# Graph layer 1 in chunks of two, two and one edge tiles, the ReLU half of its first product made transposed in PSUM

## Chip, cores and metric

One core of one Trainium2 chip. The metric is device time in microseconds (us) of one execution of the whole program; a lower time is better. The kernel before takes 2054.31 us (median of 3 runs, 2052.67 to 2055.02).

## What is computed

Two graph layers over 2500 nodes of 256 features and 80000 edges sorted by destination, each with a residual and a layer norm. Layer 0 sums relation-weighted messages. Layer 1, the one that the change touches, is, cut to what matters:

```python
ei = concat([x[src], edge_attr], axis=-1)           # 256 + 64 features per edge
core = maximum(ei @ W1 + b1, 0.0) @ W2 + b2
gate = sigmoid(ei @ Wg + bg)
agg = segment_sum(gate * core, dst)
out = layernorm(agg + x)                            # and x + out, normed again
```

## The kernel before

Edges come in tiles of 128 and groups of five tiles (`GROUP`): 625 tiles, 125 groups. Layer 0 ends with a table in HBM (`h_table`, 512 numbers per node): x @ [W1 | Wg] for the node part, with the biases b1 and bg added. Layer 1 then needs, for an edge, only the gathered table row plus the edge's 64 features times [W1 | Wg].

Layer 1 (`layer1` on each engine) is written as ticks, one tile per tick, ten ticks in the body of a loop over pairs of groups. No scheduler stands behind it: each engine runs its own list in the written order, and `tile_at(k, i, lag)` says which tile a step of tick k handles. For a tile t the steps are:

- POOL (L379) gathers 128 rows of the table into `rows`, a ring of ten tiles; a slot is free when the message of tile t-10 is made.
- SP loads the source numbers (L315) and the edge features (L319) one group at a time, two groups deep. ACT copies them into a reduced float type (L515, `edge_r`, upper half of the partitions the part kept, lower half the rest, which DVE subtracts out at L1072), so that one product covers both parts.
- PE, `edge_products` (L768, L769): edge features as weights, [W1 | Wg] as 512 moving columns, once with the kept part of the weights' values (`we_hi`) and once with the rest (`we_lo`), into `bank[0]` or `bank[1]`.
- DVE (L1126) adds the gathered rows to all 512 columns and writes them back to `rows`.
- PE (L778) turns the 256 columns of the ReLU half by two transpositions of 128x128 into `bank[2]` or `bank[3]`.
- ACT: sigmoid of the gate half (L550); ReLU of the turned half into `h_hi` (L556), in the reduced type. DVE (L1133) makes `h_lo`, what the reduced type lost.
- PE (L789 to L794): the bias row b2 and six products of 256 columns with W2, into `bank[4]` or `bank[5]`.
- DVE (L1142): gate times core, into `msg`.
- Once per group PE adds the five messages by destination (`sums`, L742 and L746, with a one-hot matrix that DVE makes at L912), ACT keeps the result (L541), PE folds and turns it (L756, `turn`), DVE adds it to the running sums (L1115).

In a tick PE's list is: transpositions of tile t-1, edge products of tile t+1, second product of tile t-3, then the group's sums or fold if due.

Of the kernel before, what the change touches and what calls it, by code (L numbers as in the profile page):

```python
# [5 lines left out]
F32 = mybir.dt.float32  # L6
# [7 lines left out]
GROUP = 5  # L14
RING0 = 5
# [9 lines left out]
def build(nc, x, xT, src, dst, etype, edge_T, basis, comp, loop_w, bias0,  # L25
# [8 lines left out]
    PAIRS = G // 2  # L34
    NWIN = 2 * -(-N // (2 * WIN))
# [12 lines left out]
    with ctx:  # L48
# [83 lines left out]
        h_hi = sb("h_hi", [P, GROUP, D], F32R)  # L132
        h_lo = sb("h_lo", [P, GROUP, D], F32R)
# [122 lines left out]
        def ticks(eng, tick):  # L256


            for i in range(2):
                for k in range(2 * GROUP):  # L260
                    tick(k, i)
            with eng.Fori(2, PAIRS) as i:
                for k in range(2 * GROUP):
                    tick(k, i)
            for k in range(3 * GROUP + 3):
                tick(k, PAIRS)

        def tile_at(k, i, lag):


            if static(i) and not 0 <= 2 * GROUP * i + k - lag < TILES:
                return None
            return 2 * GROUP * i + (k - lag), (k - lag) % (2 * GROUP), (k - lag) % GROUP, (k - lag) % 2

        def group_at(k, i, lag):


            at = tile_at(k, i, lag)
            if at is None or (k - lag) % GROUP:
                return None  # L280
            return 2 * i + (k - lag) // GROUP, ((k - lag) // GROUP) % 2
# [66 lines left out]
        def _(pool):  # L348
# [22 lines left out]
            def gather_row(k, i, lag):  # L371
                t, ten, five, _ = tile_at(k, i, lag)
                if at := group_at(k, i, lag):
                    pool.wait_ge(src1_in[at[1]], 16 * (i + (k - lag) // (2 * GROUP) + 1))
                    settle(pool)
                if not (static(t) and t < 2 * GROUP):
                    pool.wait_ge(msg_ready, t - (2 * GROUP - 1))
                    settle(pool)
                pool.indirect_dma_start(  # L379
                    out=rows[:, ten, :], out_offset=None, in_=h_table,  # L380
                    in_offset=bass.IndirectOffsetOnAxis(ap=src_slot[:, ten // GROUP, five:five + 1], axis=0)
                ).then_inc(row_in[ten], 16)

            def tick(k, i):
                if tile_at(k, i, -GROUP):
                    gather_row(k, i, -GROUP)

            for t in range(GROUP):
                gather_row(t, 0, 0)
            ticks(pool, tick)  # L390
# [19 lines left out]
        def _(act):  # L410
# [98 lines left out]
            def split_hi(g, q, i):  # L509


                act.wait_ge(edge_in[q], 32 * (i + 1))
                if not (static(g) and g < 2):
                    act.wait_ge(z_ready, GROUP * (g - 1))
                act.activation(edge_r[:, q, :], edge_f[:, q, :], ACT.Copy).then_inc(edge_hi, 1)  # L515
# [19 lines left out]
            def layer1(windows):  # L535
# [7 lines left out]
                def tick(k, i):  # L543
                    at = group_at(k, i, -GROUP)
                    if at and not (static(at[0]) and at[0] < 2):
                        split_hi(*at, i + (k + GROUP) // (2 * GROUP))
                    if at := tile_at(k, i, 1):
                        t, ten, _, _ = at
                        act.wait_ge(pre_ready, t + 1)
                        act.activation(rows[:, ten, D:2 * D], rows[:, ten, D:2 * D], ACT.Sigmoid).then_inc(gate_ready, 1)  # L550
                    if at := tile_at(k, i, 1):
                        t, _, five, two = at
                        act.wait_ge(turned, t + 1)
                        if not (static(t) and t < GROUP):
                            act.wait_ge(core_ready, t - (GROUP - 1))
                        act.activation(h_hi[:, five, :], bank[2 + two][:, 0:D], ACT.Relu).then_inc(hi_ready, 1)  # L556
                    if windows == 1:
                        if at := group_at(k, i, 13):
                            keep(at[0])
                    elif at := group_at(k, i, 11):  # L560
# [6 lines left out]
                    if windows == 1 and static(i) and i == PAIRS:  # L567
                        for b, when in ((0, 5), (1, 8)):
# [3 lines left out]
                        if k == 13:  # L572
                            deviation(0, 0)
# [35 lines left out]
        def _(pe):  # L609
# [123 lines left out]
            def layer1(windows):  # L733
# [26 lines left out]
                def edge_products(k, i, lag):  # L760

                    t, ten, five, two = tile_at(k, i, lag)
                    if at := group_at(k, i, lag):
                        pe.wait_ge(edge_split, 2 * (at[0] + 1))
                    if not (static(t) and t < 2):
                        pe.wait_ge(pre_ready, t - 1)
                    lhs = edge_r[:, ten // GROUP, five * P:(five + 1) * P]
# [3 lines left out]
                def tick(k, i):  # L771
                    if at := tile_at(k, i, 1):
                        t, ten, _, two = at
                        pe.wait_ge(pre_ready, t + 1)
                        if not (static(t) and t < 2):
                            pe.wait_ge(lo_ready, t - 1)
# [3 lines left out]
                        last.then_inc(turned, 1)  # L780
                    if tile_at(k, i, -1):
                        edge_products(k, i, -1)
                    if at := tile_at(k, i, 3):
                        t, _, five, two = at
                        pe.wait_ge(lo_ready, t + 1)
                        if not (static(t) and t < 2):
                            pe.wait_ge(msg_ready, t - 1)
                        to = bank[4 + two][:, 0:D]
                        pe.matmul(to, ones_r[:, :], b2_r[:, :], start=True, stop=False)  # L789
                        for c in range(C):  # L790
                            part = slice(c * P, (c + 1) * P)
                            pe.matmul(to, h_hi[:, five, part], w2_hi[:, c, :], start=False, stop=False)  # L792
                            pe.matmul(to, h_hi[:, five, part], w2_lo[:, c, :], start=False, stop=False)  # L793
                            last = pe.matmul(to, h_lo[:, five, part], w2_hi[:, c, :], start=False, stop=(c == C - 1))  # L794
                        last.then_inc(core_ready, 1)
                    if windows == 1 and (at := group_at(k, i, 11)):
# [3 lines left out]
                    if windows > 1 and (at := group_at(k, i, 11)):  # L800
                        g, q = at
                        pe.wait_ge(msg_ready, GROUP * (g + 1))
# [437 lines left out]
```

## Time and profile before

| | before |
|---|---|
| median of 3 runs | 2054.31 us (2052.67 to 2055.02) |
| the profiled execution's own time | 2050.35 us |
| its span, first to last instruction | 2048.4 us |
| PE matmul busy | 1677.3 us (82%) |
| PE weight load busy | 1495.5 us (73%) |
| DVE busy | 1402.6 us (68%) |
| POOL busy | 1229.0 us (60%) |
| ACT busy | 629.8 us (31%) |
| DMA | 152 GB/s over the span |

The shares are means over two stages that differ: layer 0 fills about the first 830 us, layer 1 the stretch from about 860 to 1990 us, and a tail of final norms the rest. A record of a matmul is pipelined, so its duration is longer than the step to the next one; the chain of waits gives the time that each instruction holds the path.

### The profile page before, as it was taken

What the parts mean: (1) busy time and instruction counts of PE and PEld (TensorE: products, weight loads), DVE (VectorE), ACT (ScalarE), POOL (GpSimd) and SP (SyncE); (2) the same over time, 40 slices, a digit from 0 to 9 for tenths busy, and PEclk for the clock granted to TensorE, in tenths of its full rate; (3) what the DMA queues carried; (4) which work ended last, traced back from release to release, by engine and by line L of the source; (5) the groups of instructions that cost most, each with busy time, mean ns of one, the idle gap of its engine ahead of it and who ended that gap; (6) DMA issues with size and microseconds to landing.
All of it is one profiled execution on the core that took longest, in us unless ns stands there. A gap on an engine that the chain in (4) does not pass through costs nothing.

```text
span 2048.4 us, 44272 instructions
## 1 busy us (share of the span) xinstructions
PE 1677.3 (82%) x12561; PEld 1495.5 (73%) x12561; DVE 1402.6 (68%) x3397; ACT 629.8 (31%) x1617; POOL 1229.0 (60%) x1272
## 2 busy tenths in 40 slices
PE   4676776776676676799999959999996999999991
PEld 3565665666655565599999959999995999989980
DVE  5434444344344334599999959999995999989976
ACT  3000000000000000354555524544552455544453
POOL 7777777777777776355555535555553555555533
PEclk8788888887798888899999989999998999999995
DMA  5344444444444343566666656666665666666631
GB/s 155 106 121 114 122 122 116 119 124 115 113 123 123 110 122 112 150 192 188 186 186 188 190 150 188 188 189 186 187 186 162 183 189 185 188 186 188 186 106 50
DMA packets 160310, 312.11 MB, mean 152 GB/s; under 512 B 66178, under 2 KB 81497, under 8 KB 160253
## 3 DMA queue, kind: packets, MB, share of 16 engines
q0 software_dynamic: 80000, 245.84, 41.9%
q1 hardware_dynamic: 63967, 49.97, 9.0%
q10 hardware_dynamic: 16286, 15.69, 2.7%
q8 instruction: 18, 0.29, 0.1%
q14 instruction: 39, 0.32, 0.0%
HBM read 298.58 MB, written 12.80 MB: 152 GB/s over the span
## 4 chain that ended last, share of the span: by engine, by line
PE 53%; POOL 27%; issue 10%; DMA 4%; DVE 2%; SPq 2%; POOLq 0%; ACT 0%; DVEq 0%; ACTq 0%
POOL x_rows L361 27%; PE bank L778 7%; PE bank L768 7%; PE bank L792 7%; PE bank L769 7%; PE bank L793 7%; PE bank L794 7%; PE bank L789 4%; PE bank L742 3%; PE bank L756 2%; SPq L315 2%; DMA edge_f<-in_edge_T 1%; PE bank L671 1%; DMA rows<-node_table,src_slot 1%; DMA x_rows<-in_x,src_slot 1%
## 5 line engine op out<-in xcount | busy, mean ns | idle before, releaser
L379 POOL DMA_INDIRECT rows<-node_table,src_slot x625 | 590.4, 945 | 572.3 <-DVE msg L1142 292.5
L361 POOL DMA_INDIRECT x_rows<-in_x,src_slot x625 | 615.6, 985 | 192.8 <-issue 188.6
L671 PE MATMUL bank<-whot,x_rows 128*128 128x128 f32 x2500 | 408.8, 335 | 253.8 <-DMA x_rows<-in_x,src_slot 227.9
L671 PEld LDWEIGHTS bank<-whot,x_rows 128*128 128x128 f32 x2500 | 386.8, 245 | 294.6 <-issue 172.4
L1126 DVE TENSOR_TENSOR rows<-bank,rows 128x512 f32<-128x512 f32 x625 | 431.9, 691 | 71.6 <-PE bank L769 50.7
L556 ACT ACTIVATE h_hi<-bank 128x256 fp32r<-128x256 f32 x625 | 239.7, 384 | 523.9 <-PE bank L778 513.8
L792 PE MATMUL bank<-w_hi,h_hi 128*128 128x256 f32 x1250 | 351.2, 281 | 0.0
L793 PE MATMUL bank<-w_lo,h_hi 128*128 128x256 f32 x1250 | 348.6, 279 | 0.0
L794 PE MATMUL bank<-w_hi,h_lo 128*128 128x256 f32 x1250 | 347.6, 278 | 0.0
L768 PE MATMUL bank<-we_hi,edge_r 128*128 128x512 f32 x625 | 303.7, 486 | 4.2 <-DVE edge_r L1072 4.2
L778 PE MATMUL bank<-ident,rows 128*128 128x128 f32 x1250 | 251.1, 283 | 49.7 <-DVE h_lo L1133 44.6
L954 DVE TENSOR_TENSOR sumT<-sumT,bank 128x256 f32 x125 | 52.8, 422 | 346.1 <-PE bank L671 329.4
L1133 DVE SCALAR_TENSOR_TENSOR h_lo<-bank,h_hi 128x256 fp32r<-128x256 f32 x625 | 259.9, 416 | 6.3
L550 ACT ACTIVATE rows<-rows 128x256 f32<-128x256 f32 x625 | 256.0, 410 | 9.4 <-DVE rows L1126 8.5
L1142 DVE TENSOR_TENSOR msg<-rows,bank 128x256 f32<-128x256 f32 x625 | 256.3, 410 | 2.3 <-PE bank L794 2.2
L792 PEld LDWEIGHTS bank<-w_hi,h_hi 128*128 128x128 f32 x1250 | 235.4, 188 | 27.5
L769 PE MATMUL bank<-we_lo,edge_r 128*128 128x512 f32 x625 | 249.3, 399 | 0.0
L793 PEld LDWEIGHTS bank<-w_lo,h_hi 128*128 128x128 f32 x1250 | 236.0, 189 | 0.0
L794 PEld LDWEIGHTS bank<-w_hi,h_lo 128*128 128x128 f32 x1250 | 235.5, 188 | 0.0
L778 PEld LDWEIGHTS bank<-ident,rows 128*128 128x128 f32 x1250 | 150.3, 149 | 63.6 <-DVE rows L1126 52.2
L789 PE MATMUL bank<-b_r,ones_r 128*128 128x256 f32 x625 | 177.6, 284 | 0.0
L1072 DVE TENSOR_TENSOR edge_r<-edge_f,edge_r 64x320 fp32r<-64x320 f32 x250 | 122.2, 489 | 62.0 <-ACT edge_r L515 54.6
(100 smaller groups left out, 1630.8 us busy)
## 6 DMA issues: line engine op xcount, KB each, us to landing
edge_f<-in_edge_T SPq DMA_DIRECT2D x250, 160.0 KB, 3.4
x_rows<-in_x,src_slot POOLq DMA_INDIRECT x625, 2.8
rows<-node_table,src_slot POOLq DMA_INDIRECT x625, 3.5
node_table<-table_s ACTq DMA_DIRECT2D x20, 250.0 KB
src_slot<-in_src SPq DMA_DIRECT2D x250, 2.5 KB, 1.8
xT_s<-in_xT ACTq DMA_DIRECT2D x20, 125.0 KB
x_rows<-x_s ACTq DMA_DIRECT2D x20, 125.0 KB
x_beta_rows<-xb_s ACTq DMA_DIRECT2D x20, 125.0 KB
```

Source lines behind the costliest of these rows:

```text
L361: pool.indirect_dma_start(out=x_rows[:, q * GROUP + j, :], out_offset=None, in_=x, in_offset=bass.IndirectOffsetOnAxis(ap=src_slot[:, q, j ...
L379: pool.indirect_dma_start(out=rows[:, ten, :], out_offset=None, in_=h_table, in_offset=bass.IndirectOffsetOnAxis(ap=src_slot[:, ten // GRO ...
L671: last = pe.matmul(bank[5 + slot][:, c * NB * WIN:(c + 1) * NB * WIN], x_rows[:, q * GROUP + j, c * P:(c + 1) * P], whot[:, slot, j, :, :] ...
L768: pe.matmul(bank[two][:, :], lhs, we_hi[:, :], start=True, stop=False)
L769: pe.matmul(bank[two][:, :], lhs, we_lo[:, :], start=False, stop=True).then_inc(z_ready, 1)
L778: last = pe.transpose(bank[2 + two][:, c * P:(c + 1) * P], rows[:, ten, c * P:(c + 1) * P], ident[:, :])
L789: pe.matmul(to, ones_r[:, :], b2_r[:, :], start=True, stop=False)
L792: pe.matmul(to, h_hi[:, five, part], w2_hi[:, c, :], start=False, stop=False)
L793: pe.matmul(to, h_hi[:, five, part], w2_lo[:, c, :], start=False, stop=False)
L794: last = pe.matmul(to, h_lo[:, five, part], w2_hi[:, c, :], start=False, stop=(c == C - 1))
L1126: dve.tensor_tensor(rows[:, ten, :], bank[two][:, :], rows[:, ten, :], ALU.add).then_inc(pre_ready, 1)
L1133: dve.scalar_tensor_tensor(out=h_lo[:, five, :], in0=bank[2 + two][:, 0:D], scalar=0.0, in1=h_hi[:, five, :].bitcast(F32), op0=ALU.max, op ...
```

## The change

Layer 1 works in chunks: a group of five tiles is two tiles, two tiles, one tile (`CHUNKS`), six chunks per pair of groups (`PER`), and a tick is a chunk. PE makes the ReLU half of the first product transposed at once: pieces of [W1] are the weights, and the edges of the chunk the moving columns. The gathered rows' ReLU half is added in the same PSUM bank by accumulating transpositions (`turn_rows`, `start=False`). The gate half is made as before, with edges as weights, into a bank of its own. DVE then adds rows to the gate half alone, and DVE and ACT treat two tiles per instruction. POOL waits for a free slot per chunk. The waits of PE change: `turn_rows` waits for the gathers themselves (`row_in`), the edge products for `lo_ready` and `pre_ready` of the chunk before.

```diff
+CHUNKS = ((0, 2), (2, 2), (4, 1))
...
-        h_hi = sb("h_hi", [P, GROUP, D], F32R)
-        h_lo = sb("h_lo", [P, GROUP, D], F32R)
+        h_hi = sb("h_hi", [P, 2, C, 2 * P], F32R)
+        h_lo = sb("h_lo", [P, 2, C, 2 * P], F32R)
...
+            def gather_rows(q, g, i):
+                pool.wait_ge(src1_in[q], 16 * (i + 1))
+                settle(pool)
+                for part, (five, width) in enumerate(CHUNKS):
+                    if not (static(g) and g < 2):
+                        pool.wait_ge(msg_ready, PER * i + (PER // 2 * q + part) - (PER - 1))
+                        settle(pool)
+                    for j in range(five, five + width):
+                        pool.indirect_dma_start(
...
 # ACT
+                    if at := chunk_at(k, i, 0):
+                        act.wait_ge(turned, u + 1)
+                        if not (static(u) and u < 2):
+                            act.wait_ge(core_ready, u - 1)
+                        act.activation(h_hi[:, six % 2, :, 0:width * P], pre_turned(six), ACT.Relu).then_inc(hi_ready, 1)
...
+                        act.wait_ge(pre_ready, u + 1)
+                        gates = rows[:, ten:ten + width, D:2 * D]
+                        act.activation(gates, gates, ACT.Sigmoid).then_inc(gate_ready, 1)
...
 # PE, edge_products
-                    pe.matmul(bank[two][:, :], lhs, we_hi[:, :], start=True, stop=False)
-                    pe.matmul(bank[two][:, :], lhs, we_lo[:, :], start=False, stop=True).then_inc(z_ready, 1)
+                    if not (static(u) and u < 2):
+                        pe.wait_ge(lo_ready, u - 1)
+                        pe.wait_ge(pre_ready, u - 1)
+                    edges = edge_r[:, q, five * P:(five + width) * P]
+                    for c in range(C):
+                        for part in (we_hi, we_lo):
+                            pe.matmul(bank[six % 2][:, c * 2 * P:(c * 2 + width) * P], part[:, c * P:(c + 1) * P], edges,
+                                      start=(c == 0 and part is we_hi), stop=False, skip_group_check=True)
+                    for j in range(width):
+                        lhs = edge_r[:, q, (five + j) * P:(five + j + 1) * P]
+                        to = bank[2 + six % 2][:, j * D:(j + 1) * D]
+                        pe.matmul(to, lhs, we_hi[:, D:2 * D], start=True, stop=False)
+                        last = pe.matmul(to, lhs, we_lo[:, D:2 * D], start=False, stop=True)
+                    last.then_inc(z_ready, 1)
+
+                def turn_rows(u, six, it):
+                    _, _, ten, width = tiles_of(six)
+                    for j in range(width):
+                        pe.wait_ge(row_in[ten + j], 16 * (it + 1))
                         for c in range(C):
-                            last = pe.transpose(bank[2 + two][:, c * P:(c + 1) * P],
-                                                rows[:, ten, c * P:(c + 1) * P], ident[:, :])
+                            at = (c * 2 + j) * P
+                            last = pe.matmul(bank[six % 2][:, at:at + P], rows[:, ten + j, c * P:(c + 1) * P], ident[:, :],
+                                             is_transpose=True, start=False, stop=(j == width - 1 and c == C - 1),
+                                             skip_group_check=True)
+                    last.then_inc(turned, 1)
...
+                def tick(k, i):
+                    if at := chunk_at(k, i, 0):
+                        turn_rows(*at)
+                    if chunk_at(k, i, -1):
+                        edge_products(k, i, -1)
+                    if at := chunk_at(k, i, 1):
+                        second_product(at[0], at[1])
+                    if windows == 1 and (at := group_at(k, i, 2, 2)):
                         g, q = at
-                        pe.wait_ge(msg_ready, GROUP * (g + 1))
+                        pe.wait_ge(msg_ready, PER // 2 * (g + 1))
                         sums(q, q, g)
...
 # DVE
-                        dve.tensor_tensor(rows[:, ten, :], bank[two][:, :], rows[:, ten, :], ALU.add).then_inc(pre_ready, 1)
+                        gates = rows[:, ten:ten + width, D:2 * D]
+                        dve.tensor_tensor(gates, by_edge(2, six), gates, ALU.add).then_inc(pre_ready, 1)
```

How PE's list reads, in the unrolled second round of layer 1. `rows` are the gathered rows, `edge_r` the edges, `we` the edge part of [W1 | Wg], `h` the ReLU half, `w` W2; the last two numbers are partitions and moving columns of the output. Before, one tick of one tile:

```order
L778 MATMUL bank<-ident,rows 128x128 [waits lo_ready,pre_ready]
L778 MATMUL bank<-ident,rows 128x128
L768 MATMUL bank<-we_hi,edge_r 128x512 [waits pre_ready]
L769 MATMUL bank<-we_lo,edge_r 128x512
L789 MATMUL bank<-b_r,ones_r 128x256 [waits msg_ready,lo_ready]
L792 MATMUL bank<-w_hi,h_hi 128x256
L793 MATMUL bank<-w_lo,h_hi 128x256
L794 MATMUL bank<-w_hi,h_lo 128x256
L792 MATMUL bank<-w_hi,h_hi 128x256
L793 MATMUL bank<-w_lo,h_hi 128x256
L794 MATMUL bank<-w_hi,h_lo 128x256
```

And now, the head of the second tick of a group: transpositions of a chunk of two, then the edge products of the chunk of one.

```order
L798 MATMUL bank<-ident,rows 128x128 [waits row_in2]
L798 MATMUL bank<-ident,rows 128x128
L798 MATMUL bank<-ident,rows 128x128 [waits row_in3]
L798 MATMUL bank<-ident,rows 128x128
L782 MATMUL bank<-edge_r,we_hi 128x128 [waits pre_ready,lo_ready]
L782 MATMUL bank<-edge_r,we_lo 128x128
L782 MATMUL bank<-edge_r,we_hi 128x128
L782 MATMUL bank<-edge_r,we_lo 128x128
L787 MATMUL bank<-we_hi,edge_r 128x256
L788 MATMUL bank<-we_lo,edge_r 128x256
L811 MATMUL bank<-b_r,ones_r 128x256 [waits msg_ready,lo_ready]
```

Two products of 512 columns for the tile have become four of 128 (turned) and two of 256 (gate); in a chunk of two they become four and four of 256 columns for two tiles. The transpositions keep their number and size, two per tile, and stand in runs of four, four and two.

DVE's list in the same round, before, a tick with nothing of the group's in it and the next:

```order
L1126 TENSOR_TENSOR rows<-bank,rows 128x512 [waits z_ready,row_in8]
L1133 SCALAR_TENSOR_TENSOR h_lo<-bank,h_hi 128x256 [waits hi_ready]
L1142 TENSOR_TENSOR msg<-rows,bank 128x256 [waits core_ready,gate_ready]
L1126 TENSOR_TENSOR rows<-bank,rows 128x512 [waits z_ready,row_in9]
L1133 SCALAR_TENSOR_TENSOR h_lo<-bank,h_hi 128x256 [waits hi_ready]
```

And now, the two ticks of a chunk of two and the next chunk of two:

```order
L1157 TENSOR_TENSOR msg<-rows,bank 128x512 [waits core_ready,gate_ready]
L1169 TENSOR_TENSOR rows<-bank,rows 128x2x256 [waits z_ready,row_in6,row_in5]
L1171 SCALAR_TENSOR_TENSOR h_lo<-bank,h_hi 128x512 [waits hi_ready]
L1157 TENSOR_TENSOR msg<-rows,bank 128x256 [waits core_ready,gate_ready]
L936 TENSOR_LOAD base_row
```

The message now stands ahead of the gate's addition, and each of the three operations covers two tiles; the addition covers 256 columns of a tile where it covered 512.

## Rows read from the trace of the kernel before

**Rows 1.** The page, busy time of each engine over the span.
```profile
PE 1677.3 (82%) x12561; PEld 1495.5 (73%) x12561; DVE 1402.6 (68%) x3397; ACT 629.8 (31%) x1617; POOL 1229.0 (60%) x1272
```

**Rows 2.** Stretches: start:end and length, busy us by engine, PEclk, DMA share, GB/s.
```profile
0.00:830.00 830.00, 562.77 (x3142) 491.68 (x3142) 352.02 (x906) 53.57 (x70) 618.55 (x632) 0.84 0.43 119
860.00:1990.00 1130.00, 1088.27 (x9301) 983.08 (x9299) 1000.70 (x2348) 544.14 (x1483) 577.02 (x611) 0.98 0.64 182
1300.00:1387.66 87.66, 87.66 (x752) 79.23 (x752) 81.22 (x191) 44.01 (x120) 47.09 (x51) 1.00 0.66 187
```

**Rows 3.** The chain of waits, 1300 to 1310 us: start us, us on the path, what.
```profile
1301.39 0.22 PE bank L778 x2
1301.61 0.24 PE bank L768
1301.85 0.23 PE bank L769
1302.08 0.12 PE bank L789
1302.20 0.12 PE bank L792
1302.33 0.12 PE bank L793
1302.44 0.11 PE bank L794
1302.56 0.11 PE bank L792
1302.67 0.11 PE bank L793
1302.78 0.12 PE bank L794
...
1305.91 0.36 PE bank L756 x4
1306.27 0.25 PE bank L778 x2
...
1307.82 0.57 PE bank L742 x8
1308.38 0.11 PE bank L746 x8
1308.50 0.37 PE bank L778 x2
```

**Rows 4.** Groups of instructions, 1300 to 1387.66 us: busy us, mean ns, idle before.
```profile
L1126 DVE TENSOR_TENSOR rows<-bank,rows 128x512 f32<-128x512 f32 x50 | 34.6, 691 | 5.3 <-PE bank L769 4.2
L1133 DVE SCALAR_TENSOR_TENSOR h_lo<-bank,h_hi 128x256 fp32r<-128x256 f32 x50 | 20.8, 416 | 0.6
L1142 DVE TENSOR_TENSOR msg<-rows,bank 128x256 f32<-128x256 f32 x50 | 20.5, 410 | 0.0
L556 ACT ACTIVATE h_hi<-bank 128x256 fp32r<-128x256 f32 x50 | 19.2, 384 | 43.1 <-PE bank L778 42.2
L515 ACT ACTIVATE edge_r<-edge_f 128x640 fp32r<-128x640 f32 x10 | 7.4, 736 | 0.5
L794 PE MATMUL bank<-w_hi,h_lo 128*128 128x256 f32 x100 | 27.8, 278 | 0.0
L742 PE MATMUL bank<-msg,hot 128*32 128x256 f32 x80 | 6.4, 391 | 0.0
```

**Rows 5.** Timeline of PE in layer 0, 568 to 573 us, then its stretch row.
```profile
570.21 2.47 PE L671 MATMUL bank<-whot,x_rows 128*128 128x128 f32 x20
572.51 0.81 PE L643 MATMUL bank<-basis_sb,stage 128*125 128x256 f32 x3
568.00:573.00 5.00, 5.00 (x30) 3.69 (x29) 2.45 (x6) 0.00 (x0) 3.78 (x5) 1.00 0.36 103
```

**Rows 6.** Waits from 900 to 1980 us: total us, times, longest.
```profile
POOL rows L379 <- DMA src_slot<-in_src: 46.4, 3, 22.8
```

More of the change, by code:

```diff
@@ L369, in _ @@
             pool.wait_ge(xb_out, 16 * NT)
[L371 to L390, printed above, removed]
+            def gather_rows(q, g, i):
[7 more added lines that the diff above has]
+                        pool.indirect_dma_start(
+                            out=rows[:, q * GROUP + j, :], out_offset=None, in_=h_table,
+                            in_offset=bass.IndirectOffsetOnAxis(ap=src_slot[:, q, j:j + 1], axis=0)
+                        ).then_inc(row_in[q * GROUP + j], 16)
+            rounds(pool, 2, gather_rows)
             pool.wait_ge(weights_in, 16 * 16)
@@ L760, in edge_products @@
                 def edge_products(k, i, lag):
-                    t, ten, five, two = tile_at(k, i, lag)
-                    if at := group_at(k, i, lag):
+                    u, six, _ = chunk_at(k, i, lag)
+                    q, five, _, width = tiles_of(six)
+                    if at := group_at(k, i, lag, 0):
                         pe.wait_ge(edge_split, 2 * (at[0] + 1))
-                    if not (static(t) and t < 2):
-                        pe.wait_ge(pre_ready, t - 1)
-                    lhs = edge_r[:, ten // GROUP, five * P:(five + 1) * P]
@@ L789, in tick, with second_product @@
+                def second_product(u, six):
+                    _, _, _, width = tiles_of(six)
+                    pe.wait_ge(lo_ready, u + 1)
+                    if not (static(u) and u < 2):
+                        pe.wait_ge(msg_ready, u - 1)
+                    for j in range(width):
+                        to = bank[4 + six % 2][:, j * D:(j + 1) * D]
                         pe.matmul(to, ones_r[:, :], b2_r[:, :], start=True, stop=False)
                         for c in range(C):
-                            part = slice(c * P, (c + 1) * P)
@@ L792, in tick @@
[L792 to L796, printed above, removed]
+                            hi = h_hi[:, six % 2, c, j * P:(j + 1) * P]
@@ L1127, in tick @@
-                    added = group_at(k, i, 17) if windows == 1 else None
+                    if at := chunk_at(k, i, 2):
+                        u, six, _ = at
+                        _, _, ten, width = tiles_of(six)
+                        if (at := group_at(k, i, 2, 0)) and not (static(at[0]) and at[0] < 2):
+                            dve.wait_ge(sum1_ready, (at[0] - 1) * windows)
+                        dve.wait_ge(gate_ready, u + 1)
+                        dve.wait_ge(core_ready, u + 1)
+                        dve.tensor_tensor(msg[:, ten:ten + width, :], rows[:, ten:ten + width, D:2 * D],
+                                          by_edge(4, six), ALU.mult).then_inc(msg_ready, 1)
@@ L1128, in tick @@
+                    added = group_at(k, i, 5, 2) if windows == 1 else None
                     if added:
                         base = base_of(added[0])
[L1130 to L1135 removed]
```

140 lines of the change are left out of this document (62 added, 78 removed).

## The prediction

> **What bounds the kernel now.** Read the stretches first [rows 2]. Layer 0, up to about 830 us, holds PE busy for 563 us of 830 and is not touched by the change. Layer 1, 860 to 1990 us, is the stretch at stake, and in a steady piece of it, 1300 to 1387.66 us, PE is busy for all 87.66 us at a granted clock of 1.00, that is at 2.4 GHz, while DVE is busy for 81.22, POOL for 47.09 and ACT for 44.01. The page's 82% and 68% [rows 1] are means over all stages and would hide this. A full busy column alone proves little, since pipelined matmul records overlap, so read the chain of waits next [rows 3]: from one transposition to the same one of the next tile there is PE and nothing else, each piece as long as an instruction holds the path. One tile is 0.22 (two transpositions, L778) + 0.24 + 0.23 (edge products of 512 columns, L768 and L769) + 0.81 (bias row and six products of 256 columns, L789 to L794: three at 0.12, three at 0.11, and 0.12 for the last) = 1.50 us. Five tiles are 7.50, the fold adds 0.36 and the sums 0.57 + 0.11, and the pairs of transpositions behind these two take 0.25 and 0.37 in place of 0.22: together 8.72 us a group. L742 has eight records a group and 80 in the piece [rows 4], so ten groups take 87.66 us, 8.77 each. The sum of PE's own pieces explains 8.72 of them. DVE's 8.12 us a group is close behind, but it is DVE that waits for PE (4.2 us of L1126's 5.3 idle) and not the reverse. What PE's list costs is therefore what the change is worth; there are 125 groups, so 0.1 us a group is 12.5 us.
>
> **The change on PE.** Transpositions stay two a tile with the same shapes, and accumulating is the same instruction with another flag: no change, 0. The second product, sums and fold keep their instructions: 0. What differs is the first product. A chunk of two tiles had 2 x 0.47 us of L768 and L769; now it has eight products of 256 columns, and a 512-column product at 0.235 is just two 256-column ones at 0.1175, as L792 to L794 confirm (0.11 to 0.12) [rows 3]. So a chunk of two costs what it did, 0.94. The chunk of one is different: its gate half is two products of 256 columns, 0.235, and its ReLU half is four products of 128 columns with four different weight tiles, where half of 0.47, 0.235, stood before. The price n of a reduced-type product of 128 columns is in no row. From below: half of a 256-column one, 0.06. From above: a plain float product of 128 columns with 128x128 weights in layer 0, ten of them (20 records, two a product) from 570.21 to 572.51 us at a clock of 1.00, so 0.23 each [rows 5]. Nearest in shape are the transpositions, 128 weight columns and 128 moving ones, 0.11 each although they stream half of what L793 streams in 0.12; and the fold, four records with 128x128 weights and only 32 moving columns, takes 0.36, so 0.09 a record [rows 3]. Both say that a fresh 128x128 weight tile costs about 0.1 us however little streams through it. I take n = 0.11. Then four cost 0.44 in place of 0.235: +0.205 us a group, +25.6 us in all.
>
> Here a rule of the Trainium skill differs a little: TensorE: Matmul & The Clock Gate, Back-to-back issue gap, gives about 81 ns per matmul in a stream of weight loads and matmuls at 128 columns. By it, as an estimate, the four would cost 0.324 and the change +11 us, some 2065 us. The rows above show no 128-column instruction below 0.11, so the sum goes by the rows.
>
> **The change elsewhere.** DVE: three operations per tile, 691 + 416 + 410 ns [rows 4], 7.59 us a group, become three per chunk. At 512 elements I price each by L1126's 691, at 256 by the old 410 to 416: three times (2 x 0.691 + 0.41) = 5.4 us. DVE loses 2.2 us of 8.12 a group, and this gains nothing, because the path does not run through DVE; should PE ever become shorter, DVE no longer stands behind it. ACT: two ReLUs and two sigmoids of 512 elements lie between L556's 384 ns and L515's 736 for 640, about 0.62; fewer instructions, under PE's cover: 0. POOL issues the same 625 gathers with fewer waits; a slot now comes free per chunk, later by at most a tile, with POOL busy for 47 of 88 us: 0. SP's loads are the same. Two stalls of about 22.8 us, of three waits of POOL for the source numbers that sum to 46.4 [rows 6], stay: 0.
>
> New waits. PE's list gets the edge products behind `lo_ready` of the chunk before, with the whole second product queued behind them. Behind `turn_rows`, 0.44 us for two tiles, come ACT's ReLU (0.62) and DVE's subtraction (0.69). DVE must first make a message and a gate addition, and starts some 0.28 us after the last product was issued (L794's record is 278 ns long [rows 4]). So `lo_ready` falls about 0.28 + 3 x 0.69 = 2.35 us into a tick. The shortest tick with a chunk of two is the one with the fold: 0.44 + 0.94 + 0.81 + 0.36 = 2.55, and the demand comes after the next transpositions, at 2.99. Slack 0.6 us; the other ticks are 3.45 and 2.93 with no more in front. The wait costs 0. Filling and draining the shorter list of ticks can change by a tile or two, 1.5 us each, either way: 0.
>
> **Sum.** The profiled execution took 2050.35 us, its span 2048.4. 2050.35 + 25.6 = 2075.95; the median of the runs shown is 3.96 above that execution, so the forecast for a median is 2079.9, rounded to 2080 us, 1.2% slower. Its own range is 2066 to 2092: n from 0.09 to 0.13, a few us of fill, drain and of the two stalls.
>
> **Rivals.** (1) The narrow product falls to the speed of plain float: n = 0.23, four cost 0.92, +0.685 us a group, +85.6, so 2140 us. For it: it has half the columns of any reduced-type product in the trace, so no row forbids it. Against: every 256-column one runs at four times the plain rate (0.11 against L671's 0.23 for half the columns), and nothing seen ties this to width. 13%. (2) The weight loads are partly hidden: n = 0.09 as in the fold, +0.125 a group, +15.6, so 2070 us; it decides if the loads of four narrow products in a row overlap as the fold's four records seem to. For it: the fold's row. Against: the first of the fold's four loads can lie under the product before it, which leaves the other three at about 0.11. 12%. The Trainium skill's gap above would put this case at 2065. (3) Not slower: the loads are wholly hidden because the narrow products stand among wide ones, n = 0.06, +0, so 2054 us; it decides as soon as the next load finishes within 0.06 us. For it: loads overlap everywhere in PEld (79 of 88 us). Against: the transpositions' 0.11, also among wide ones. 13%, of which 5 for slightly faster. (4) Faster: a switch between transposing and multiplying costs something, up to the 0.15 us by which the pair behind the sums exceeds the plain pair [rows 3]. Runs of transpositions fall from five to three a group, so two switches at 0.15 give back 0.30 against 0.205: -0.095 a group, -12 us, 2042 us; it decides from 0.10 a switch. Against: behind L794 the pair takes 0.22, just twice 0.11, so the switch is nearly free. 6%. (5) The new wait bites: DVE's hand-overs between three dependent steps cost 1 us a tick in place of the counted 0.3, the slack of 0.6 becomes -0.4, once a group, +50 on top of 26: 2130 us. 6%.
>
> **How the numbers follow.** The forecast has 50%. About 0.2%, 4 us, is what a measurement of this kernel can tell from no change. Faster: 6 from (4) and 5 from (3), 11%. Same: 8 from (3). Slower: the forecast and (1), (2), (5), 81%. The range runs from 2050, which takes in most of (3), to 2142, which takes in (1) and (5); it leaves out (4), some faster part of (3) and the cases beyond (1).
>
> **What would show it.** Right: PE still has no idle time in layer 1, a group takes about 8.97 us, and in the chain the four 128-column products L782 take about 0.44 us; DVE is busy for some 66% of a group. Rival (1): they take 0.9. Rival (3): 0.24. Rival (4): a run of four transpositions plus its neighbours is shorter than its parts. Rival (5): PE's waits name `h_lo` on DVE, a few hundred times. The forecast is wrong at its root if PE's own pieces per group come out below 8.72 us, or if PE turns out idle in a steady group.

## The result, and the profile after

The changed kernel took 2069.07 us (median of 4 runs, 2067.24 to 2070.19) against 2054.66 (4 runs, 2052.67 to 2056.01) for the kernel before: ratio 1.007, 95% interval 1.0053 to 1.0087. It is slower by 14.4 us, where 25.6 were forecast. Its profiled execution took 2067.24 us, with a span of 2065.3. (PE is TensorE and PEld its weight loads, DVE is VectorE, ACT ScalarE, POOL GpSimd, SP SyncE.)

The page after, busy time over the span (before: [rows 1]), and the stretches (before: [rows 2]; columns: start:end, length, busy us of PE, PEld, DVE, ACT, POOL, granted clock, DMA share, GB/s):

```profile
PE 1710.2 (83%) x14061; PEld 1585.6 (77%) x14061; DVE 1176.6 (57%) x2647; ACT 585.8 (28%) x1117; POOL 1231.4 (60%) x1272
```

```profile
860.00:1990.00 1130.00, 1097.63 (x10575) 1050.09 (x10574) 765.01 (x1580) 492.88 (x974) 575.10 (x608) 0.98 0.66 181
1300.00:1387.66 87.66, 87.66 (x854) 83.90 (x846) 60.80 (x126) 39.40 (x79) 45.69 (x49) 1.00 0.66 181
```

In the steady piece PE is still busy for every microsecond, at a granted clock of 1.00 (2.4 GHz), and issues about a hundred records more; DVE falls from 81.22 to 60.80. DVE's groups (1300 to 1390 us) show the chunks at work, two tiles per instruction at the price of L1126 before [rows 4]:

```profile
L1169 DVE TENSOR_TENSOR rows<-bank,rows 128x512 f32<-128x512 f32 x20 | 13.7, 687 | 4.9 <-issue 4.9
L1157 DVE TENSOR_TENSOR msg<-rows,bank 128x512 f32<-128x512 f32 x20 | 13.7, 684 | 15.8 <-PE bank L817 15.8
L1171 DVE SCALAR_TENSOR_TENSOR h_lo<-bank,h_hi 128x512 fp32r<-128x512 f32 x20 | 13.6, 680 | 0.0
```

The chain of waits (start us, us on the path, what) holds the answer to [rows 3]; first the products of a chunk of two, then those of the chunk of one, then the sums of this group and the next:

```profile
1303.54 0.44 PE bank L798 x4
1303.98 0.47 PE bank L782 x4
1304.45 0.12 PE bank L787
...
1305.74 0.36 PE bank L766 x4
1306.10 0.47 PE bank L798 x4
1306.57 0.40 PE bank L782 x4
1306.97 0.17 PE bank L787
1307.14 0.12 PE bank L788
...
1308.90 0.57 PE bank L752 x8
...
1317.89 0.57 PE bank L752 x8
```

Four turned products of 256 columns (two tiles) hold the path for 0.47 us. Four of 128 columns (one tile) hold it for 0.40, and the gate product behind them for 0.17 in place of 0.12: 0.57 for the five, against 0.59. **Half the columns saved next to nothing.** From sums to sums a group takes 8.99 us, and everything in the chain between these two is PE's.

**Where the time went.** I took from each trace the end of the first record of every group's sums (L742 before, L752 after). That gives the period (the median distance from one group's sums to the next; in runs 2 and 8 to 11 below, where the distances alternate, half the median over two groups), the way in (from the first gather of layer 1 to the first sums), the excess (from the first sums to the last, less 124 periods) and the tail behind the last sums:

| | way in | period | excess | tail | span |
|---|---|---|---|---|---|
| before | 25.7 | 8.766 | 37.2 | 59.3 | 2048.4 |
| after | 19.3 | 8.993 | 31.7 | 59.1 | 2065.3 |

The steady groups cost 124 x 0.227 = +28.1 us. Given back are 6.4 on the way in, 5.5 of the excess and 0.2 of the tail; the first gather came 0.8 us later. Sum: +16.8 of the 16.9 us by which the spans differ. (The distances before alternate a little too, 8.75 and 8.77; over two groups the period is 8.760, which moves 0.7 us from the excess to the steady cost.) The excess is two stalls less some short groups at the ends; runs 6 and 7 below, which have no stalls, show those ends as -4.8 after and -7.5 before, so the stalls themselves went from 44.7 to 36.5 us (-8.2) and the way in and the ends together gave 3.7.

### The profile page after: what moved, and what is told of

It is laid out like the page before. It is cut to its first block, busy times and chain, and to the rows that moved or that the text cites. A ratio compares the mean times of both kernels' runs of the same rounds, so it can differ in the third digit from the quotient of the medians.

```text
span 2065.3 us, 43753 instructions
## 1 busy us (share of the span) xinstructions
PE 1710.2 (83%) x14061; PEld 1585.6 (77%) x14061; DVE 1176.6 (57%) x2647; ACT 585.8 (28%) x1117; POOL 1231.4 (60%) x1272
## 4 chain that ended last, share of the span: by engine, by line
PE 54%; POOL 28%; issue 10%; DMA 3%; DVE 2%; SPq 2%; POOLq 0%; ACT 0%; DVEq 0%; ACTq 0%
POOL x_rows L375 27%; PE bank L782 8%; PE bank L798 7%; PE bank L816 7%; PE bank L817 7%; PE bank L815 7%; PE bank L787 4%; PE bank L788 3%; PE bank L811 3%; PE bank L752 3%; PE bank L766 2%; SPq L329 2%; DMA rows<-node_table,src_slot 1%; DMA edge_f<-in_edge_T 1%; PE bank L681 1%
## 5 line engine op out<-in xcount | busy, mean ns | idle before, releaser
L1157 DVE TENSOR_TENSOR msg<-rows,bank 128x512 f32<-128x512 f32 x375 | 223.5, 596 | 241.0 <-PE bank L817 240.8
L558 ACT ACTIVATE h_hi<-bank 128x512 fp32r<-128x512 f32 x375 | 197.4, 527 | 550.2 <-PE bank L798 549.7
L816 PE MATMUL bank<-w_lo,h_hi 128*128 128x256 f32 x1250 | 350.9, 281 | 0.0
L1169 DVE TENSOR_TENSOR rows<-bank,rows 128x512 f32<-128x512 f32 x375 | 223.9, 597 | 68.6 <-issue 60.1
L1171 DVE SCALAR_TENSOR_TENSOR h_lo<-bank,h_hi 128x512 fp32r<-128x512 f32 x375 | 223.0, 595 | 65.0 <-ACT h_hi L558 65.0
L782 PE MATMUL bank<-edge_r,we_hi 128*128 128x256 f32 x750 | 218.0, 314 | 36.5 <-DVE edge_r L1103 36.5
L816 PEld LDWEIGHTS bank<-w_lo,h_hi 128*128 128x128 f32 x1250 | 235.5, 188 | 0.0
L566 ACT ACTIVATE rows<-rows 128x512 f32<-128x512 f32 x375 | 210.9, 562 | 76.9 <-DVE rows L1169 76.4
L798 PE MATMUL bank<-ident,rows 128*128 128x128 f32 x1250 | 209.9, 282 | 5.0 <-DMA rows<-node_table,src_slot 5.0
L782 PE MATMUL bank<-edge_r,we_lo 128*128 128x256 f32 x750 | 192.6, 280 | 0.0
L787 PE MATMUL bank<-we_hi,edge_r 128*128 128x256 f32 x625 | 173.2, 294 | 0.0
L782 PEld LDWEIGHTS bank<-edge_r,we_hi 128*128 128x128 f32 x750 | 143.5, 191 | 37.7 <-issue 32.8
```

The lines of the kernel that those rows point to most:

```text
L782: pe.matmul(bank[six % 2][:, c * 2 * P:(c * 2 + width) * P], part[:, c * P:(c + 1) * P], edges, start=(c == 0 and part is we_hi), stop=Fal ...
L787: pe.matmul(to, lhs, we_hi[:, D:2 * D], start=True, stop=False)
L798: last = pe.matmul(bank[six % 2][:, at:at + P], rows[:, ten + j, c * P:(c + 1) * P], ident[:, :], is_transpose=True, start=False, stop=(j ...
L816: pe.matmul(to, hi, w2_lo[:, c, :], start=False, stop=False)
L1157: dve.tensor_tensor(msg[:, ten:ten + width, :], rows[:, ten:ten + width, D:2 * D], by_edge(4, six), ALU.mult).then_inc(msg_ready, 1)
L1169: dve.tensor_tensor(gates, by_edge(2, six), gates, ALU.add).then_inc(pre_ready, 1)
```

## Experiments

My theory after the result: the steady cost is the chunk of one alone, whose four narrow products cost what wide ones do, and the stalls and the way in gave back the rest. Rivals: the cost comes with the turned form in any chunk; the new order of waits costs something; VectorE's relief already pays for part. The runs in one table; medians are to be compared through the ratio to the kernel before, which ran beside each of them on the same chip.

| run | median us | ratio, 95% interval | period | excess |
|---|---|---|---|---|
| 1 wide edges | 2069.09 | 1.0078 [1.0062, 1.0095] | 8.993 | 31.7 |
| 2 pairs | 2049.53 | 0.9989 [0.998, 0.9997] | 8.797 | 36.2 |
| 3 narrow weights | 2049.23 | 0.9986 [0.9975, 0.9996] | 8.833 | 32.4 |
| 4 copy first | 2073.63 | 1.0105 [1.0089, 1.0121] | 8.993 | 36.8 |
| 5 before, copy last | 2053.82 | 1.0004 [0.9995, 1.0014] | 8.766 | 37.7 |
| 6 after, pieces | 2034.48 | 0.99 [0.9882, 0.9917] | 8.993 | -4.8 |
| 7 before, pieces | 2008.62 | 0.9781 [0.9761, 0.9801] | 8.766 | -7.5 |
| 8 pairs, pieces | 2008.95 | 0.9784 [0.9771, 0.9797] | 8.797 | -6.1 |
| 9 more VectorE work | 2079.37 | 1.0131 [1.0112, 1.015] | 9.070 | 32.0 |
| 10 run 8, bias on VectorE | 1959.38 | 0.9556 [0.9543, 0.9569] | 8.369 | 1.0 |
| 11 run 7, bias on VectorE | 2115.56 | 1.0315 [1.0292, 1.0338] | 9.630 | -7.7 |

### What the narrow product costs

**Run 1.** The narrow products stream 256 columns again; half of the result is not read.

```diff
-                    edges = edge_r[:, q, five * P:(five + width) * P]
+                    edges = edge_r[:, q, (five + width - 2) * P:(five + width) * P]
...
-                            pe.matmul(bank[six % 2][:, c * 2 * P:(c * 2 + width) * P], part[:, c * P:(c + 1) * P], edges,
+                            pe.matmul(bank[six % 2][:, c * 2 * P:(c * 2 + 2) * P], part[:, c * P:(c + 1) * P], edges,
...
```

> In a chunk of one tile the four products of the ReLU half stream 256 columns (the last two tiles of the group) in place of 128; the extra columns go to a half bank that nothing reads. Theory A (each of the four is held by its 128x128 weight load, about 0.11 us, whatever streams under it): the four go from 0.40 to 0.47 us on the path, a group from 8.99 to about 9.05, some +4 to +8 us on 2069, so 2073 to 2077. Rival B (they stream in 0.06 and the added time of a group sits elsewhere): twice the columns add 4 x 0.06, +0.23 us a group, +29, so 2098.

Measured: the period is 8.993 us, that of the changed kernel to the last digit. In the chain:

```profile
1307.12 0.47 PE bank L782 x4
...
1309.71 0.47 PE bank L782 x4
1310.19 0.12 PE bank L787
```

The narrow chunk's four (at 1309.71, behind the fold) take what a chunk of two's (at 1307.12) take, and the gate product behind them is back at 0.12, so the five take 0.59 in place of 0.57. Twice the columns were free; even the 4 to 8 us that my theory expected did not come.

**Run 2.** No chunk of one: chunks of two run on across the groups' borders (the first tile of a group may share a chunk with the last of the group before), so that only the last of the 625 tiles stands alone.

```diff
-CHUNKS = ((0, 2), (2, 2), (4, 1))
+FIRST = (0, 2, 5, 7)
+LAST = (2, 4, 7, 9)
...
```

> Chunks of two throughout: chunks run on across groups (tiles 4 and 5 of ten are a chunk), so 312 chunks of two and one last chunk of one; the loop body covers four groups in place of two. Nothing else of the change is undone. Theory A (the four narrow products are the whole cost of the change on PE): a group falls from 8.99 to 8.76 us, 125 x 0.23 = 29 us, so 2040 us, below the kernel before by what start and stalls give. Rival B (the cost is that of the new order, waits or accumulating transpositions): a group stays at 8.9 to 9.0 and the time near 2065. Rival C (the body of twice the length costs instruction fetches): PE shows idle time once per body, and the time lies above 2069.

Measured: period 8.797, 0.196 less than after, so nearly all of the steady cost goes with the chunk of one; for the turned form itself at most 0.03 to 0.04 us a group are left. The time is that of before and misses the 2040 of theory A: the stalls and the way in are not shorter here than in the changed kernel (excess 36.2 against 31.7, way in 20.8 against 19.3). Rival C is out: in the steady piece PE is busy for 87.66 of 87.66 us with the longer body too. What is left of the period stands in the chain at the fold, every other time:

```profile
1310.11 0.11 PE bank L772 x8
1310.22 0.56 PE bank L782 x4
...
1316.85 0.36 PE bank L782 x4
```

**Run 3.** Back in the changed kernel, half of the weights' columns in the narrow products; the other half of their result is left out.

```diff
+                            half = P * width // 2
-                            pe.matmul(bank[six % 2][:, c * 2 * P:(c * 2 + width) * P], part[:, c * P:(c + 1) * P], edges,
+                            pe.matmul(bank[six % 2][0:half, c * 2 * P:(c * 2 + width) * P],
+                                      part[:, c * P:c * P + half], edges,
...
```

> The changed kernel, but each of the four turned products of a chunk of one takes 64 of its 128 weight columns, so it fills 64 partitions (left out: the upper half of the edge part of the ReLU half for the fifth tile of each group; the other products and all other work are as in the changed kernel). Theory A (a product's price is the load of its weights, and goes with the weight columns): the narrow four take about 0.24 us in place of 0.40 + 0.17 - 0.12 = 0.45, a group 8.78 to 8.80 us in place of 8.993, the time falls by 24 to 26 us to about 2044. Rival B (a product under 256 columns costs about 0.11 us whatever its weights and its moving columns are): group 8.99, time 2067 to 2070, no change against the changed kernel.

Measured: 8.833, 0.160 us a group less, 0.04 per narrow product. The chain, behind the fold as above:

```profile
1303.60 0.36 PE bank L766 x4
1303.97 0.47 PE bank L800 x4
1304.43 0.24 PE bank L783 x4
1304.68 0.17 PE bank L789
```

0.24 in place of 0.40. The moving columns had no price between 128 and 256 (run 1), the weight columns have one, so theory A stands, short of its 8.78 to 8.80 us a group and of its 2044 us. The Trainium skill (TensorE: Matmul & The Clock Gate, LDWEIGHTS) says that a weight load goes with the number of weight columns P, about P / 1.2 ns: by it, an estimate, 107 ns for 128 columns and 53 for 64. The 113 ns measured for 128 agree; of the 53 to be saved per product 40 came. Fewer weight columns also mean fewer output partitions; the runs do not part these two.

### What gave time back

The stall in the chain of waits, before and after (SPq is SyncE's queue):

```profile
1174.85 7.05 DMA rows<-node_table,src_slot
1182.13 16.22 SPq L315
...
1199.12 8.46 DMA edge_f<-in_edge_T
```

```profile
1181.39 7.62 DMA rows<-node_table,src_slot
1189.25 16.58 SPq L329
...
1206.58 8.47 DMA edge_f<-in_edge_T
```

The loads of 2.5 KB of source numbers sit 16 us in a queue, and the edges come behind. In front of them SP has issued one load of the node features of 2500 KB; the same again some 375 us later. PE's busy time of 1150 to 1250 us, for before, after, and the changed kernel with that load in pieces (run 6):

```profile
1150.00:1250.00 100.00, 79.11 (x665) 71.41 (x664) 71.59 (x169) 38.52 (x107) 42.01 (x44) 0.90 0.59 168
```

```profile
1150.00:1250.00 100.00, 83.39 (x792) 79.68 (x792) 56.97 (x118) 36.36 (x72) 42.67 (x46) 0.91 0.62 173
```

```profile
1150.00:1250.00 100.00, 100.00 (x969) 95.72 (x968) 70.32 (x146) 45.21 (x89) 52.77 (x56) 1.00 0.68 188
```

PE idles for 20.9 us before and 16.6 after. In the kernel before, ACT's copy of the edges (L515) stands at the head of its tick, so ACT waits for the late edges before it makes the sigmoid and the ReLU of the tile; in the changed kernel it stands behind them. DVE's half of the same split (L1072) moved too, from the head of DVE's tick to its end (L1103).

**Runs 4 and 5.** The changed kernel with the copy at the head, and the kernel before with the copy behind the tile's ReLU: on each the same three lines of ACT are moved, up in run 4 (shown) and down in run 5.

```diff
+                    at = group_at(k, i, -3, 0)
+                    if at and not (static(at[0]) and at[0] < 2):
+                        split_hi(*at, i + (k + 3) // PER)
                     if at := chunk_at(k, i, 0):
...
-                    at = group_at(k, i, -3, 0)
...
```

> The changed kernel with one step moved: ACT's copy of the next group's edges (the one that waits for the edge load) stands at the head of the tick, ahead of the ReLU and the sigmoid, as it did in the kernel before. Theory A (what the change gave back, about 5.6 us at the start of layer 1 and 4 us at each of the two stalls, comes from ACT holding the edge copy behind its own chunk): start and stalls go back, 2069 + 10 to 14, so 2079 to 2083, with the steady group still 8.99. Rival B (it comes from gathers by chunk, or from the relief of DVE): no change, 2069.

> The kernel before with one step moved: ACT's copy of the next group's edges stands at the end of the tick, behind the sigmoid and the ReLU of the tile, as in the changed kernel. Theory A: while ACT waits for the edge load one more tile (1.5 us) goes through, at the start and at each stall: 2054.7 - 3 to 5, so 2050 to 2052, steady group 8.77. Rival B: no change, 2054.7.

Measured: run 4's excess rises by 5.1 us, with period and way in (19.5) as they were; its median is 4.5 us above that of run 1 on the same chip, where 10 to 14 were expected. In the changed kernel the copy's place is worth 5 of the 8 us. Run 5 changes nothing, a miss. It moved ACT's half of the split only, and DVE's half, still at the head of its tick, now stops DVE's list instead (waits from 900 to 1980 us: in total, times, longest; before, then run 5):

```profile
DVE edge_r L1072 <- ACT edge_r L515: 48.3, 5, 22.5
```

```profile
DVE edge_r L1072 <- ACT edge_r L515: 108.7, 116, 21.9
```

That may be why nothing was gained; no run moves DVE's half.

Neither run moved the way in (19.5 and 25.6), which I had partly put down to the copy's place in its tick. ACT's copy of the third group's edges starts when they land; the rows of before, run 4 and run 5:

```profile
854.21 0.74 ACT L515 ACTIVATE edge_r<-edge_f 128x640 fp32r<-128x640 f32 x1 [4.17 <-DMA edge_f<-in_edge_T]
```

```profile
851.52 0.74 ACT L523 ACTIVATE edge_r<-edge_f 128x640 fp32r<-128x640 f32 x1 [2.72 <-DMA edge_f<-in_edge_T]
```

```profile
856.90 0.74 ACT L515 ACTIVATE edge_r<-edge_f 128x640 fp32r<-128x640 f32 x1 [2.59 <-DMA edge_f<-in_edge_T]
```

That is 15.0, 14.6 and 14.9 us behind the first gather, and from there to the start of the first sums it takes 10.2, 4.5 and 10.2 us. In the lists of before this copy belongs to tick 5 and the first sums to tick 11, six ticks of a tile later; in the changed kernel to ticks 3 and 4, one tick of a chunk later. So the way in seems to be shorter by the distance of these two steps in the list, and not by the place within a tick; no run changed that distance alone.

**Runs 6, 7 and 8.** The two big loads of node features in twenty pieces each, spread over the loop, in the changed kernel, in the kernel before, and in run 2's.

```diff
-                    sp.dma_start(f_x[0:NODE_TILE, :, :], by_tile(x1_dram)).then_inc(x1_in, 16)
+                sp.dma_start(f_x[0:NODE_TILE, n, :], x1_dram[n * NODE_TILE:(n + 1) * NODE_TILE, :]).then_inc(x1_in, 16)
...
```

> The changed kernel, with the two loads of 2.56 MB that SP puts ahead of the source and edge loads (x1 and x1 + beta for the final norms) cut into twenty pieces of 128 KB each, one piece of each after every three pairs of groups. Theory A (the two stalls of layer 1 are these loads standing ahead of the edges, some 36 us over what steady groups take): no idle time of PE longer than a few us in layer 1, 2069 - 33 to 37, so 2032 to 2036. Rival B (the pieces cost as much as the two blocks, since the DMA has to move them anyway): 2060 or more.

> The kernel before with the same cut of the two loads. Theory A: the stalls of 44 us in all go, 2053 - 40 to 45, so 2008 to 2013; and the change, measured between this and the run on the changed kernel with the same cut, costs 24 us in place of 15, since the 8 us that it gave back at the stalls are no longer there: the ratio is 1.012. Rival B: the difference between the two stays at 14 to 16 us, the give-back lies elsewhere.

> Chunks of two throughout and the two loads cut. Theory A: 2049.5 less its two stalls of about 41 us, so 2008 to 2012, within 4 us of the kernel before with the loads cut: a group is 8.80 against 8.77 us (+4 us), and filling and draining the list give some 4 back. Rival B (DVE's 2.2 us less a group is worth something once the stalls are gone): 2003 or less.

Measured: the stalls are gone in all three. Without them the change costs 2034.48 - 2008.62 = 25.9 us, where 24 were expected; run 8 ends level with run 7. So the change is paid in the steady groups, and the stalls had hidden some of it.

### What VectorE's relief is worth

**Run 9.** One more operation of VectorE per chunk, into a spare tile.

```diff
+                        dve.tensor_tensor(spare[:, six % 3, 0:width * D], iota[:, 0:width * D], iota[:, 0:width * D], ALU.add)
```

> The changed kernel with one more operation of DVE per chunk, as long as one of its own (512 or 256 numbers per partition, constants added into a spare tile that nothing reads), so that DVE is again busy for some 8 us a group. Theory A (the relief of DVE gains nothing, PE alone sets the pace): 2069, a group at 8.99. Rival B (DVE's chain is close behind PE, the relief is what kept the loss to 14 us): a group at 9.2 or more, 2095 or more.

Measured: +0.077 us a group, between the two; VectorE is busy for 73.99 of 87.66 us, still less than the 81.22 of before. The chain shows one place, the edge products behind the sums, which take 0.47 in the changed kernel and 0.58 here:

```profile
1306.44 0.37 PE bank L799 x2
1306.81 0.58 PE bank L783 x4
```

PE waits there for VectorE's part of the edge split. The split and the first weight load that reads it, in run 9 and then in the changed kernel:

```profile
1305.54 0.89 DVE L1104 TENSOR_TENSOR edge_r<-edge_f,edge_r 64x320 fp32r<-64x320 f32 x2
1306.64 0.19 PEld L783 LDWEIGHTS bank<-edge_r,we_hi 128*128 128x128 f32 x1
```

```profile
1308.07 0.89 DVE L1103 TENSOR_TENSOR edge_r<-edge_f,edge_r 64x320 fp32r<-64x320 f32 x2
1309.68 0.19 PEld L782 LDWEIGHTS bank<-edge_r,we_hi 128*128 128x128 f32 x1
```

In run 9 the load follows the split's end by 0.21 us in each of the four groups from 1300 to 1340 us, in the changed kernel by about 0.7. So VectorE has time to spare in sum, but only about 0.5 us in that place of its list.

**Runs 10 and 11.** The bias b2 is added by VectorE in place of PE's bias-row product, in run 8 (chunks) and in run 7 (the kernel before's single tiles). Run 10, shown here, also moves the message one step down VectorE's list, behind the gate's addition, where the bias now stands ahead of it; in run 11 the message keeps its place.

```diff
-                        pe.matmul(to, ones_r[:, :], b2_r[:, :], start=True, stop=False)
...
+                        dve.tensor_tensor(core[:, six[0] % 2, 0:width, :], by_edge(4, six),
+                                          b2_bc[:, :].rearrange("p (o d) -> p o d", o=1).to_broadcast([P, width, D]),
+                                          ALU.add).then_inc(biased, 1)
...
```

> The kernel with chunks of two across groups and the node features loaded in pieces (2009 us), in which VectorE adds the bias b2 to the broadcast edge part of the second product's operand, in place of TensorE's bias-row product per tile: TensorE loses one product of about 0.12 us a tile, VectorE gains one 128x512 addition of some 0.69 us a chunk of two, 1.7 us a group, and goes from some 5.9 to 7.6 us of a group. Theory A (TensorE still sets the pace, and what VectorE got free in the change can be spent): group 8.80 - 0.60 = 8.2 us, about 74 us less, 1935 to 1950. Rival B (VectorE's slack is the 0.6 to 1 us of lateness that its added operation showed in the run before, so the split of the edges or the product with the gate comes late and TensorE waits): group 8.5 to 8.9, 1970 to 2020.

> The kernel before, node features loaded in pieces (2009 us), in which VectorE adds the bias b2 to every tile's second product, in place of TensorE's bias-row product; the same exchange as in the run that took 1959 us, but without chunks and without the turned ReLU half. TensorE loses 5 x 0.12 = 0.6 us of its 8.77 us a group, VectorE gains five 128x256 additions of 0.41 us, 2.05 us, on top of 8.12. Theory A (VectorE's time counts as soon as it passes TensorE's, so the change's 2.2 us a group are what makes the exchange pay): a group takes 10.2 us or more, about +177 us, 2180 to 2230 us. Rival B (the two engines were not that close, since part of VectorE's busy time is waiting inside its records): a group 8.2 to 8.8, 1940 to 2010 us, and the chunks are not needed for the gain.

Measured: with the chunks the period falls to 8.369 and the time to **1959.38 us, 4.4% under the kernel before**, of which 2.2% are the loads in pieces (run 8); without them it rises to 9.630 and 2115.56. The steady stretch of run 10, then of run 11:

```profile
1300.00:1387.66 87.66, 86.86 (x835) 81.23 (x837) 79.23 (x146) 40.58 (x72) 51.11 (x53) 1.00 0.70 199
```

```profile
1300.00:1387.66 87.66, 79.82 (x639) 67.46 (x638) 86.52 (x220) 44.19 (x109) 43.47 (x46) 1.00 0.64 178
```

In run 10 PE is almost full and VectorE has 79 of 88; in run 11 VectorE is almost full and PE waits. Run 10's period is above the 8.2 expected: 0.43 of 0.60 us came. The rest goes at the hand-over of run 9. Once in two groups the chain has 0.12 us without work and then 0.70 us for four edge products in place of 0.47, which makes the 0.17 us a group that are missing; the weight load of these products stands idle for 0.32 us and starts 0.21 us behind the end of VectorE's split, as in run 9:

```profile
1311.63 0.12 issue
1311.75 0.70 PE bank L801 x4
```

```profile
1311.72 0.19 PEld L801 LDWEIGHTS bank<-edge_r,we_hi 128*128 128x128 f32 x1 [0.32 <-issue]
```

So run 10 lies between its two theories: theory A has the direction and the bound, rival B the late split. Run 11 stayed under its 2180, as VectorE's records overlap (below), and far above rival B's 2010. VectorE's slack decides whether this exchange pays: with it PE stays the bound, without it VectorE becomes the bound. The two kernels differ in the order of their lists and in the size of their instructions too, so that the slack acts alone is not shown.

## Why the prediction was right, and where it was off

- **PE bounds layer 1: right.** PE is busy for 87.66 of 87.66 us before and after, and the runs that changed PE's list (2, 3) moved the period by what the chain said.
- **A chunk of two costs what it did: right.** 0.47 us for four products, and run 2 has only +0.03 a group, which the chain puts at the fold (rows under run 2): in every other group it stands directly behind the sums and takes 0.56 in place of 0.36 us, while the transpositions, no longer behind the sums there, lose their extra 0.15.
- **n = 0.11: right.** The five products of the narrow chunk take 0.57; less one wide product (0.1175) that is 0.113 each. (The chain puts 0.40 on the four, where 0.44 was named, and the rest on the gate product behind them.) Forecast +0.205 us a group, measured +0.227. The reason given, that a fresh 128x128 weight tile costs about 0.1 us however little streams through it, agrees with runs 1 and 3, which leave open whether it is the weight columns or the output partitions. The rule weighed there, 81 ns a product (the Trainium skill, TensorE: Matmul & The Clock Gate, Back-to-back issue gap), does not hold here; the measurement decides.
- **Rivals (1) to (3)**, n = 0.23, 0.09 and 0.06: the same row, 0.113, decides against them. That the time, 2069, is the 2070 of rival (2) is chance: n is not 0.09, and terms put at nothing gave the difference back. **(4)**, a gain from fewer switches: no run shows one; the transpositions in the chain cost 0.11 each in a run of four (0.44) as in a pair (0.22). **(5)**, the new wait: it does not bite, as PE is never idle in the steady piece.
- **Stalls "stay: 0" and filling and draining "either way: 0": the step that failed.** They gave back 8.2 and 3.7 us, and so the change cost little more than half of what was forecast. The wait was read as POOL's, for the source numbers, at its head [rows 6]. What held the tile was also ACT's copy of the late edges at the head of its tick, which the diff moves. The row of waits for it from 900 to 1980 us (in total, times, longest), before and then after:

```profile
ACT edge_r L515 <- DMA edge_f<-in_edge_T: 52.3, 7, 23.3
```

```profile
ACT edge_r L523 <- DMA edge_f<-in_edge_T: 34.8, 2, 17.8
```

The change makes this move, and DVE's half of the split moves with it; neither was priced. Run 4 gives ACT's move 5.1 of the 8.2 us; the rest is open. What shortens the way in is read from the lists and not tested. With 25.6 + 2.5 (n and pieces) - 8.2 - 3.7 - 0.2 + 0.8 the spans' 16.8 comes out.
- **DVE's relief "gains nothing": right for this kernel**, with the addition that runs 9 and 10 made: the 2.2 us cannot be spent without loss, since one hand-over had only about 0.5 us. DVE was busy for 60.80 of 87.66 us, 69%, where 66% was forecast.

## What to carry to other kernels

Price a product by the load of its weights as well as by its columns: when an odd tile is left over, let it share a chunk across the group's border rather than run half wide, or the saving on one engine is paid on the one that bounds. Time taken off an engine that is not the bound is worth nothing until work is moved to it from the bound; the same exchange here took 0.43 us off a group (run 10 against run 8) or added 0.86 (run 11 against run 7), as VectorE had slack or had none. A stall that looks like one engine's wait should be followed into every list that can stop there, and into what lies in front in the queue: one 2500 KB load ahead of small ones cost some 22 us each time in the kernel before, 18 in the changed one.

## What the runs showed of the hardware that was not expected

- A reduced-type product of 128 columns costs almost as much as one of 256 when each has a fresh weight tile of 128 columns (0.113 against 0.118 us; run 1: no difference in the period), and 64 weight columns in place of 128 take off 0.04 us (run 3).
- DVE's records overlap, so a sum of durations overstates what an engine holds: in the kernel before those from 1300 to 1387.66 us sum to 91.0 us, in 81.2 busy ones, and in run 11 a 128x256 addition with records of 422 ns raised VectorE's busy time per group from 8.12 to 9.50 us, 0.28 for each of the five:

```profile
L1127 DVE TENSOR_TENSOR core<-bank,b_bc 128x256 f32<-128x256 f32 x50 | 21.1, 422 | 0.6
```

- After a stall PE restarts at a granted clock of 0.50 (1.2 GHz). The changed kernel's stretches behind the first stall (PE idle from 1202 to 1218 us, then at work again), and its chain where the level changes:

```profile
1218.00:1220.00 2.00, 1.71 (x8) 1.74 (x9) 1.74 (x6) 0.42 (x1) 1.39 (x3) 0.50 0.62 195
1220.00:1222.00 2.00, 2.00 (x13) 2.00 (x13) 0.00 (x0) 0.00 (x0) 1.70 (x2) 0.60 0.72 193
1222.00:1224.00 2.00, 2.00 (x20) 2.00 (x19) 1.29 (x3) 0.60 (x1) 1.14 (x2) 1.00 0.70 217
```

```profile
1221.41 0.21 PE bank L816
...
1222.02 0.12 PE bank L816
```

The same product (L816) takes 0.21 at 1.2 GHz and 0.12 at a granted clock of 1.00 (2.4 GHz).
